# Sums of scans moved to GpSimd, one transpose of a unit's gates, and fewer semaphore waits

## The edit

For chunks 2 to 8 the two sums of a forward and a backward scan run on GpSimd instead of VectorE. The backward scans of these chunks no longer write over their input in PSUM: they write over their lambdas in SBUF, and GpSimd sets the padding places of the lambdas to zero again after each sum. The bank of the column scans is therefore given back after the backward scan. The gates of a unit are laid out as 128 x (16 experts x 4 tiles), so that one transpose replaces four, and the copy to SBUF has 128 columns instead of 512. A wait is left out where an earlier wait of the same engine covers it, and the waits stand in another order. The lists of stages and banks are new throughout.

```diff
+SUM_BY_POOL = (2, 3, 4, 5, 6, 7, 8)
...
+    if kind == "add_h" and summed_by_pool(i):
+        return ("rev_h", i)
...
-        gates = sb("gates", [P, TILES, 16])
-        gates_t = sb("gates_t", [16, TOK])
+        gates = sb("gates", [P, 16 * TILES])
+        gates_t = sb("gates_t", [16 * TILES, P])
...
+        def listener():
+            heard = {}
+            def unheard(kind, u):
+                engine, i = place_of[kind, u]
+                if heard.get(engine, -1) >= i:
+                    return False
+                heard[engine] = i
+                return True
+            return unheard
...
+            def sum_scans(way, c):
+                scanned, fwd = (s_scan_w, fwd_w) if way == "w" else (s_scan_h, fwd_h)
+                back = lam["r" + way]
+                pool.wait_ge(scanned, c + 1)
+                nc.gpsimd.tensor_tensor(fwd[:, places(c)], fwd[:, places(c)], back[:, places(c)],
+                                        ALU.add).then_inc(s_pool_sum[way], 1)
+                pool.wait_ge(s_pool_sum[way], pool_sums_before(c) + 1)
+                nc.gpsimd.memset(back[:, SEQ - 1:TOK:SEQ], 0.0).then_inc(s_padded[way], 1)
...
             def gates_copy(u):
-                nc.scalar.activation(gates_t[0:e, :], spare("g_turn", u)[0:e, :], ACT.Copy).then_inc(s_gatec, 1)
+                nc.scalar.activation(gates_t[0:e * TILES, :], spare("g_turn", u)[0:e * TILES, 0:P], ACT.Copy).then_inc(s_gatec, 1)
...
             def scan_rows_back(c):
-                dve.wait_ge(s_lam["rw"], c + 1)
-                dve.wait_ge(s_fwd_w, c + 1)
-                nc.vector.tensor_tensor_scan(bank[:, ::-1], lam["rw"][:, places(c)][:, ::-1], bank[:, ::-1], 0.0, ALU.mult,
+                if unheard("fwd_w", c):
+                    dve.wait_ge(s_fwd_w, c + 1)
+                if unheard("lam_rw", c):
+                    dve.wait_ge(s_lam["rw"], c + 1)
+                out = lam["rw"][:, places(c)] if summed_by_pool(c) else bank
+                nc.vector.tensor_tensor_scan(out[:, ::-1], lam["rw"][:, places(c)][:, ::-1], bank[:, ::-1], 0.0, ALU.mult,
...
             def hidden_product(n):
-                dve.wait_ge(s_silu_h, STEP_AT[n] + 1)
-                dve.wait_ge(s_upb, n + 1)
-                if frees_hidden(n) is not None:
-                    dve.wait_ge(s_dn, frees_hidden(n) + 1)
+                if unheard("up_b", n):
+                    dve.wait_ge(s_upb, n + 1)
+                if frees_hidden(n) is not None and unheard("down", first_of_group(frees_hidden(n))):
+                    dve.wait_ge(s_dn, last_of_group(frees_hidden(n)) + 1)
+                if unheard("act", n):
+                    dve.wait_ge(s_silu_h, STEP_AT[n] + 1)
...
             def turn_gates(u):
-                for t in range(TILES):
-                    last = turn(spare("g_turn", u)[0:e, t * P:(t + 1) * P], gates[:, t, 0:e])
-                last.then_inc(s_gateturn, 1)
+                turn(spare("g_turn", u)[0:e * TILES, 0:P], gates[:, 0:e * TILES]).then_inc(s_gateturn, 1)
```

More of the change, by code:

```diff
@@ L139, in first_of_group, with last_of_group, summed_by_pool, pool_sums_before @@
     return q - q % DOWN_GROUP[layer(PAIR_UNIT[q])]
+def last_of_group(q):
+    return first_of_group(q) + DOWN_GROUP[layer(PAIR_UNIT[q])] - 1
 def two_branches(c):
     return c in BY_TANH
+def summed_by_pool(c):
+    return c in SUM_BY_POOL
+def pool_sums_before(c):
+    return sum(summed_by_pool(v) for v in range(c))
+def lambda_reader(way, c):
+    if way[0] == "r" and c and summed_by_pool(c - 1):
+        return "sum_" + way[1]
+    return {"f": "fwd_", "r": "rev_"}[way[0]] + way[1]
 def by_tanh_before(c):
@@ L232 @@
     (
[3 rows of a table removed]
[L236 removed]
[3 rows of a table removed]
[L240 removed]
[4 rows of a table removed]
[L245 to L249 removed]
[3 rows of a table removed]
[L253 removed]
[3 rows of a table removed]
[L257 to L261 removed]
[3 rows of a table removed]
[3 rows of a table added]
+    (
[3 rows of a table added]
+    (
[3 rows of a table added]
+    (
+        "p_f0 products0 p_i2 p_i4 down4 up_b17 up_a21 up_b23 e_turn3 up_b27 p_i5 down19 up_b45 up_a48 up_b49 "
+        "up_b52 up_a54 up_a57 logits4 down29 down30 up_b65 up_a68 g_turn5 up_b71 down35 x_turn4 up_a76 up_b79 "
+        "up_a81 up_a84 up_b86 up_b89 x_turn6 up_b94 "),
+    (
[3 rows of a table added]
+    (
+        "p_o0 heads0 p_o3 p_o4 up_a4 up_a5 up_b7 up_a10 logits1 up_a16 up_b18 up_a22 up_a24 up_b26 up_a29 add_h5 "
+        "up_a42 up_b43 heads5 up_a50 up_a52 x_turn2 up_b56 up_b59 up_a62 p_i7 heads7 up_b78 logits6 up_a83 down40 "
+        "down43 up_b92 up_b95 "),
+    (
[3 rows of a table added]
+    (
[3 rows of a table added]
 )
@@ L489, in metaformer @@
         s_sum_w = sem("row_scans_summed")
+        s_pool_sum = {way: sem(f"scans_summed_by_gpsimd_{way}") for way in "wh"}
+        s_padded = {way: sem(f"pads_zeroed_again_{way}") for way in "wh"}
         s_sum_wh = sem("all_scans_summed")
@@ L564, in wait_bank @@
                     eng.wait_ge(BANK_READ[reader], 2 if reader == "v_cols" else v + 1)
+        place_of = {stage: (engine, i) for engine, stages in order.items() for i, stage in enumerate(stages)}
+        def listener():
[7 more added lines that the diff above has]
+            return unheard
         def adds_pair(nc_engine, wait, q):
@@ L628, in send_gates @@
                 e = EXPERTS[layer(u)]
-                sp.dma_start(gates_dram[u, 0:e, :], gates_t[0:e, :]).then_inc(s_gsent[u % 2], 16)
+                sp.dma_start(gates_dram[u, 0:e, :].rearrange("e (t p) -> (e t) p", t=TILES),
+                             gates_t[0:e * TILES, :]).then_inc(s_gsent[u % 2], 16)
             def broadcast_gates(u):
@@ L748, in make_gates @@
                     pool.wait_ge(s_gateturn, u)
-                nc.gpsimd.tensor_tensor(gates[:, :, 0:e], pick[:, 0, :, 0:e], pick[:, 1, :, 0:e],
+                nc.gpsimd.tensor_tensor(gates[:, 0:e * TILES].rearrange("p (e t) -> p t e", t=TILES), pick[:, 0, :, 0:e], pick[:, 1, :, 0:e],
                                         ALU.add).then_inc(s_gates, 1)
@@ L768, in _ @@
                     low_parts("e", u)
+                elif kind in ("sum_w", "sum_h"):
+                    sum_scans(kind[-1], u)
                 elif kind == "b_bias":
@@ L783, in _ @@
         def _(act):
+            unheard = listener()
             def copy(dst, src):
@@ L825, in normalise @@
                 k = c % 2
-                act.wait_ge(s_rstd[n], c + 1)
-                if c >= 2:
-                    parts_ready(act, n, c - 2)
+                if c >= 2 and unheard(n + "_turn", c - 2):
                     act.wait_ge(s_turn[n], c - 1)
+                if unheard(n + "_rstd", c):
+                    act.wait_ge(s_rstd[n], c + 1)
                 tile = chunk_rows(c)
@@ L838, in normalise, with free @@
                                      ACT.Copy).then_inc(s_high[n], 1)
-            def free(s, c):
-                if same_slots(c) is not None:
+            def free(kind, s, c):
+                if same_slots(c) is not None and unheard(kind, same_slots(c)):
                     act.wait_ge(s, same_slots(c) + 1)
             def conv_columns(c):
-                act.wait_ge(s_turn["a"], c + 1)
-                free(s_po, c)
+                if unheard("a_turn", c):
+                    act.wait_ge(s_turn["a"], c + 1)
+                free("p_o", s_po, c)
                 nc.scalar.activation(conv_z[:, places(c)], spare("a_turn", c)[:, 0:tokens(c)], ACT.Copy).then_inc(s_z["a"], 1)
@@ L851, in forget_tanh @@
                 l = layer(unit(c))
-                act.wait_ge(s_pf, c + 1)
-                act.wait_ge(s_columns, 1)
-                free(s_add_w, c)
-                for way in ("fw", "rw", "fh", "rh"):
-                    free(s_lam[way], c)
+                for way in ("rh", "fh", "rw", "fw"):
+                    free("lam_" + way, s_lam[way], c)
+                free("add_w", s_add_w, c)
+                if unheard("b_cols", 0):
+                    act.wait_ge(s_columns, 1)
+                if unheard("p_f", c):
+                    act.wait_ge(s_pf, c + 1)
                 nc.scalar.activation(tanh_f[:, places(c)], spare("p_f", c)[:, 0:tokens(c)], ACT.Tanh,
@@ L861, in input_value @@
                 l = layer(unit(c))
-                act.wait_ge(s_pi, c + 1)
+                if unheard("p_i", c):
+                    act.wait_ge(s_pi, c + 1)
                 bank = spare("p_i", c)[:, 0:tokens(c)]
@@ L875, in output_tanh @@
                 l = layer(unit(c))
-                act.wait_ge(s_po, c + 1)
-                free(s_gated, c)
+                free("gate_o", s_gated, c)
+                if unheard("p_o", c):
+                    act.wait_ge(s_po, c + 1)
                 nc.scalar.activation(tanh_o[:, places(c)], spare("p_o", c)[:, 0:tokens(c)], ACT.Tanh,
@@ L881, in lambdas @@
             def lambdas(way, c):
-                act.wait_ge(s_tanh_f, c + 1)
-                act.wait_ge(s_pads, 1)
```

(203 more changed lines are left out.)

11 lines of the change are left out of this document (2 added, 9 removed), and 167 rows, old and new, of tables (BANK_USES, ORDER).

## The program it belongs to

```python
feat = x @ in_w + in_b                       # conv, on the normalised x
inp, og, fg = split(feat); inp = silu(inp); og = sigmoid(og); lam = sigmoid(fg)
s_h = scan(inp_f, lam) + flip(scan(flip(inp_f), flip(lam)))     # along H
s_w = the same along W
out = norm((s_h + s_w) . og) * gamma + beta;  x = x + out @ out_w + out_b

t = norm(x)                                  # experts, every expert on every token
layer 0: 16 experts, h = silu(t @ w1[e]) * (t @ w2[e]);  y_e = h @ w3[e]
layer 1:  8 experts, h = gelu(t @ W1[e] + b1[e]);        y_e = h @ W2[e] + b2[e]
x = x + sum over the top two experts of gate_e * y_e
```

## Where the time went without the edit

| | before |
|---|---|
| median of 3 runs | 245.34 us (244.82 to 246.64) |
| profiled execution | 244.49 us, span 242.6 us |
| mean granted TensorE clock | 0.963 |
| TensorE matmuls busy | 209.5 us (86%) |
| VectorE busy | 185.6 us (77%) |
| ScalarE busy | 174.3 us (72%) |
| GpSimd busy | 129.6 us (53%) |

### Its profile

How to read it: one execution, slowest core, us unless ns; L and a number is a source line. 1 busy time by engine, 2 the same in 40 slices (tenths; PEclk the granted TensorE clock), 3 DMA queues, 4 the chain that set the end, 5 groups by cost and what they waited for, 6 DMA issues and landing times.

```text
span 242.6 us, 3864 instructions
## 1 busy us (share of the span) xinstructions
PE 209.5 (86%) x940; PEld 127.1 (52%) x940; DVE 185.6 (77%) x539; ACT 174.3 (72%) x407; POOL 129.6 (53%) x208
## 2 busy tenths in 40 slices
PE   0966627669999996999999999999999999999991
PEld 0755414545556563574655656656455646563541
DVE  4688798999989987699978999965894797333133
ACT  5678997889665554973469943789999997885540
POOL 7148794727858765343398350896371535616021
PEclk9999956799999999999999999999999999999996
DMA  1199800084910695920890006200006200080640
GB/s 38 18 238 196 161 0 3 3 172 118 204 34 0 144 203 116 203 41 5 175 174 4 0 0 133 47 0 1 0 4 135 40 0 3 27 173 0 135 86 22
DMA packets 18545, 18.52 MB, mean 76 GB/s; under 512 B 5350, under 2 KB 12284, under 8 KB 18524
## 3 DMA queue, kind: packets, MB, share of 16 engines
q1 hardware_dynamic: 18524, 18.28, 36.7%
HBM read 17.56 MB, written 0.72 MB: 75 GB/s over the span
## 4 chain that ended last, share of the span: by engine, by line
PE 44%; DMA 12%; POOL 11%; issue 10%; ACT 10%; DVE 9%; SPq 1%; POOLq 1%; ACTq 0%; DVEq 0%
PE SPARE L1305 13%; PE SPARE L1424 12%; PE SPARE L1306 11%; DMA gates_b<-gates_dram 10%; PE SPARE L1309 5%; POOL total L572 4%; POOL rstd_a L699 2%; DMA gates_dram<-gates_t 2%; PE SPARE L1359 2%; ACT hidden L959 1%; SPq L640 1%; DVE hidden L1219 1%; PE SPARE L1370 1%; ACT norm_a L832 1%; ACT hidden L945 1%
## 5 line engine op out<-in xcount | busy, mean ns | idle before, releaser
L1305 PE MATMUL SPARE<-tok_z,up_hi 128*128 128x512 f32 x192 | 82.1, 428 | 1.6 <-ACT silu_h L939 0.8
L1306 PE MATMUL SPARE<-tok_z,up_lo 128*128 128x512 f32 x192 | 76.0, 396 | 0.0
L572 POOL TENSOR_TENSOR total<-total,weighted 128x512 f32<-128x512 f32 x39 | 50.0, 1282 | 27.3 <-DVE weighted L1242 14.2
L1424 PE MATMUL SPARE<-hidden,down 128*64 128x512 f32 x256 | 60.8, 602 | 1.0 <-issue 0.8
L939 ACT ACTIVATE silu_h<-SPARE 128x512 f32<-128x512 f32 x64 | 37.7, 598 | 25.7 <-PE SPARE L1306 25.7
L1305 PEld LDWEIGHTS SPARE<-tok_z,up_hi 128*128 128x128 f32 x192 | 36.4, 189 | 25.7 <-issue 10.0
L1219 DVE TENSOR_TENSOR hidden<-silu_h,SPARE 128x512 f32<-128x512 f32 x64 | 42.3, 675 | 3.4 <-ACT silu_h L939 3.1
L1306 PEld LDWEIGHTS SPARE<-tok_z,up_lo 128*128 128x128 f32 x192 | 36.5, 190 | 5.7
L1424 PEld LDWEIGHTS SPARE<-hidden,down 128*64 128x64 f32 x256 | 16.6, 136 | 31.6 <-issue 26.7
L959 ACT ACTIVATE hidden<-SPARE,expert_bias 128x512 f32<-128x512 f32 x32 | 22.2, 692 | 5.8 <-PE SPARE L1306 5.8
L945 ACT ACTIVATE hidden<-SPARE,expert_bias 128x512 f32<-128x512 f32 x32 | 22.1, 690 | 3.5 <-PE SPARE L1424 3.3
(11 more groups left out here) (127 smaller groups left out, 364.9 us busy)
## 6 DMA issues: line engine op xcount, KB each, us to landing
gates_b<-gates_dram SPq DMA_DIRECT2D x6, 1024.0 KB, 9.9
gates_b<-gates_dram SPq DMA_DIRECT2D x8, 512.0 KB, 6.1
up_raw<-in_L_ffn_w_dram SPq DMA_DIRECT2D x4, 384.0 KB, 7.7
gates_b<-gates_dram SPq DMA_DIRECT2D x2, 768.0 KB, 11.0
up_raw<-in_L_ffn_W_dram SPq DMA_DIRECT2D x2, 512.0 KB, 6.1
up_raw<-in_L_ffn_w_dram SPq DMA_DIRECT2D x4, 128.0 KB, 3.7
down<-in_L_ffn_w_dram SPq DMA_DIRECT2D x1, 512.0 KB, 10.3
down<-in_L_ffn_W_dram SPq DMA_DIRECT2D x1, 512.0 KB, 4.5
```

The costliest lines, as they stand in the source:

```text
L572: nc_engine.tensor_tensor(t, t, weighted[:, q % WEIGHED_RING, :], ALU.add).then_inc(s_sum, 1)
L1305: nc.tensor.matmul(dst, hi, z, start=True, stop=False)
L1306: return nc.tensor.matmul(dst, lo, z, start=False, stop=True)
L1424: last = nc.tensor.matmul(spare("down", q)[k * D:(k + 1) * D, :], w, hidden[:, at, :], start=(j == 0), stop=(j == chunks - 1))
```

## Timing with the edit

Slower: a run takes 6.8% more time than it did.

The changed kernel took 261.91 us (median of 10 runs) against 245.69 us for the kernel before. The ratio is 1.068 with a 95% interval of 1.062 to 1.074: 16.2 us slower, where 4.6 us faster was forecast. The ratio leaves out executions over 1.5% above the fastest of their kernel, which occur with either kernel. The profiled execution of the changed kernel took 261.06 us, its span is 259.2 us and the mean granted TensorE clock 0.926 (0.963 before).

A forecast was written before the change was run, and what follows sets the result against it. The prediction took VectorE to bound the kernel before 60 us and TensorE from there to about 230 us. Its gains, 2 + 2 + 0.3 + 0.3 = 4.6 us off 245.34, gave 240.8 us, range 236.8 to 246.0.

The forecast's parts named there:

- the opening's term: Opening stretch before 60 us: six sums of chunks 2 to 4 leave VectorE for GpSimd; half counted, 2 us gained.
- VectorE's relief: Opening stretch: six sums of 0.68 us leave VectorE, 4.1 us less work there; the eight later sums bring nothing.
- The gates: One transpose instead of four: about 0.25 us each time, 2 us over eight units; shorter gate copy on the last chain, 0.3 us.
- The waits left out: Waits dropped from the engines' lists, mostly over before they were read: 0.3 us gained.
- The rival: In-order GpSimd sums delay roots and gates: seven chunks lose 1.28 us each, 252 us; three chunks, 246.9; slower given 0.16.

## Review

### Why the prediction was right or wrong

**Main cause.** The change rewrote the order of stages on every engine, and in the new order the load of layer 1's up weights comes 13.6 us later (60.5 us instead of 46.9). It stands ahead of the first unit's gates in the sync engine's order, so gates that were ready at 54.1 us were sent at 61.8, their store took 6.3 us behind that 1 MB instead of 1.9, and VectorE stood 11.8 us and TensorE 10.6 us for them. Giving the load a buffer of its own brought the changed kernel from 261.9 to 249.7 us; moving only five roundings and five splits forward in the lists brought it to 249.2; delaying that load in the kernel before cost it 12.2 us (257.7), though there VectorE first stood 8.0 us for ScalarE, which itself waited for the late weights, and only then 2.5 us for the gates. So the late load accounts for 12 to 13 of the 16.2 us.

**The rest.** With two more stages put back near their old places (a rounding that waited for a load ahead of the second unit's activations, and six subtractions of VectorE in the opening) the kernel took 246.1 us, 1.002 of the kernel before (0.998 to 1.006). So the sums on GpSimd, the single transpose, the waits left out and what else is new in the lists, taken together, were worth nothing measurable once these stages had been moved, where 4.6 us had been forecast. What each of them is worth alone was not measured; a gain of one may be hidden by a loss elsewhere in the lists.

**What bounds the kernel**: the forecast had TensorE set the time after 60 us and VectorE before. The rows agree: in the changed kernel TensorE is busy for 150.58 of the 157 us from 75 to 232, VectorE for 9.83 and 9.49 of ten before 60. The loss lies in VectorE's stretch and just behind it: TensorE was busy for 3.5 us less by 60 us and for 10.4 us less from 60 to 75.

**The step that failed** is the opening's term, "I count half, 2 us" gained there, where 13.9 us of TensorE's busy time were lost by 75 us. It set VectorE's relief (4.1 us) against GpSimd's spare time (6.69 us of ten busy, 7.7 us more to fit in). It asked whether GpSimd had room, and not what waits for GpSimd's other work. Five splits of weights came to stand behind its sums or behind ScalarE's later roundings, and the last of them releases a DMA that stands ahead of the first gates in the sync engine's order. Neither the lists' new order nor the sync engine was in the sum at all: both were put at nothing without a reason. Most of the split's delay is not GpSimd's: ScalarE rounded the last pair at 56.1 to 56.7 us against 44.9 to 45.5 before, 11.2 of the 13.6 us. The remaining 2.4 us lie on GpSimd, where the split stood behind the one before it and a reciprocal root. With the sums back on VectorE the load was issued no earlier (63.4 us), though VectorE's own work was longer there.

**VectorE's relief** did not come. Fourteen sums of 0.68 us are 9.5 us, but its busy time was 185.4 us against 185.6. The third sum of each chunk, whose second operand moved from PSUM to SBUF, took 1.25 us instead of 0.69, 4.0 us over seven chunks, and other operations got longer, the twelve small subtractions for one, from 0.23 to 0.40 us in the mean or 2.0 us in all. Added up, the durations of VectorE's instructions fell by only 1.9 us, and its busy time, which counts overlaps once (six of these subtractions start 0.14 us apart and last 0.22 us), fell by 0.2 us.

**The gates** were sized well: four transposes held TensorE for 0.36 us and one holds it for 0.03 to 0.05 us, so 0.31 to 0.33 us goes each time instead of the 0.25 forecast, and the copy went from 0.57 to 0.26 us in the mean. None of it can be seen in the time. (The forecast's own sum, 245.34 - 4.6, is 240.7 us, not 240.8.)

**The waits left out** (0.3 us forecast): instructions in the trace fell from 3864 to 3445; their worth alone was not measured.

**The rival** named, GpSimd's order delaying roots and gates by 9 us, had the direction and the engine of part of the delay, but not the route. The gates were made in time; they were sent late.

### What to carry to other kernels

When stages are reordered, follow every DMA back to what releases it and forward to what stands behind it on the same issuing engine: a prefetch whose release slips can stop an urgent 32 KB transfer (here for 7.7 us ahead of its issue, and for 4.4 us more on its way). A move to an engine with spare time is costed by what already waits for that engine and by which memory the operands move to (here 1.25 us for the third sum instead of 0.69), not by the two busy shares. A list of stages is itself a part of the change, and the cheapest experiment is to move a few of its entries.

### What the runs showed of the hardware

VectorE instructions with two inputs, both in SBUF, took longer in several places of the traces where they began while GpSimd was in a sum or a split. In the changed kernel the subtractions of 128x64 took 0.22 us in the median; two of them took 1.295 and 1.291 us. They began 0.09 us into a sum of 1.30 us and 0.13 us into a split of 1.34 us on GpSimd, and ended 0.08 us after it. The third sum of a chunk ranged from 1.03 to 2.16 us; the longest began 0.04 us into a weighted sum of 1.28 us on GpSimd and ended 0.91 us after it. With the scans' sums on VectorE two of these took 1.61 and 1.63 us instead of 0.65, each begun inside a weighted sum on GpSimd.

Not every instruction beside GpSimd was stretched. With the six subtractions moved out of the opening none of the twelve took over 0.22 us; the six ran beside a reciprocal root on GpSimd (128x4, 1.04 us) and took 0.21 us. Of the changed kernel's 64 hidden products, which read one input from PSUM, 55 ran beside GpSimd's work and took 0.65 to 0.69 us, and the nine others 0.66 to 0.69. The statistics of 128x64, with one input in SBUF, took 0.20 to 0.23 us beside GpSimd's work and 0.20 to 0.22 without it.

Even unstretched the third sum took 1.03 us with both operands in SBUF, one of them read in turned order, against 0.69 with that operand in PSUM. With the fourteen sums on VectorE it took 0.99 to 1.03 us every time, while those sums, with both operands in SBUF and in straight order, took 0.65 to 0.69 us in the median. Two operands in SBUF alone thus do not make the difference; what is left is that the operand read in turned order lay in SBUF, which was not tried by itself.

A store of 32 KB took 6.3 us (6.5 in the kernel before with the late load) when issued right behind a load of 1 MB, against 1.8 (new layout) and 1.9 (old) for the same gates with that load issued 7.0 us or more ahead of them. In the changed kernel ScalarE could begin on the loaded weights at 67.96 us, and the store, issued behind that load, had landed by 68.11.
